# Angles by outer products, coefficients on GpSimd and a reordered preparation in a state-space plus gated-MLP kernel

### Which function is being tuned?

```python
dtA = A * dt[:, None]                                  # H x 64, complex
K = 2.0 * einsum('hn,hnl->hl', Cc * (exp(dtA) - 1) / A, exp(dtA[:, :, None] * arange(L))).real
y = causal_conv(x * mask, K) + x * mask * D[:, None]   # mask: position < length[b]
x = x + y * mask
gate = x @ W_gate.T + B_gate[ad] @ (A_gate[ad] @ x) * 0.5
up   = x @ W_up.T   + B_up[ad]   @ (A_up[ad] @ x) * 0.5
act  = silu(gate) * up
out  = x + act @ W_down.T + B_down[ad] @ (A_down[ad] @ act) * 0.5
```

### What was edited?

- The loads of the parameters and of the first two weight blocks, the constants, the two exponentials and the first steps on VectorE and TensorE move ahead of the branch (class `Shared`), and the stacked variant now stands directly behind it.
- The products of rate and step come from TensorE: an outer product of the rates (high and low parts) with a grid of steps writes 3 banks of angles and 3 of magnitudes, 128 x 512 each. VectorE reduces the angles from the banks, ScalarE takes sines and exponentials.
- The coefficients of K are computed by GpSimd in 17 steps, each waiting for the one before it. GpSimd also makes the LoRA masks; the four masked inputs of the first tile move from GpSimd to VectorE ("V").
- K's rows leave the banks in two whole copies (VectorE and ScalarE) and are stored by four DMAs.
- Ahead of K's sums TensorE transposes 2 weight blocks instead of 7; the other 9 stand in the plan behind them. B weights are loaded ahead of the third weight block, split in high and low parts while they are put in order (ScalarE, VectorE, GpSimd), and transposed in 18 jobs over four banks, moved by one instruction each, in turns on VectorE and ScalarE.
- From the fourth block on VectorE moves two of each four weight banks.

```diff
@@ -43,11 +43,17 @@
 RING = 3
 KINDS = 4
 JOB_BANKS = 4
-EARLY = 7
+EARLY = 2
 SLOTS = 2 * KINDS
-
-
-ANGLES, PACKED_E, TURNED_E, POWERS, PACKED_C = 7, 9, 13, 18, 32
+WAVES = 3
+ZONE = 4 * 2 * L * 4
+PRM = 26 * N * 4
+STAGE = SLOTS * L * 4
+
...
+    def sync(self, sp):
+        sem = self.sem
+        sp.dma_start(self.dt_raw[:, :], self.log_dt.rearrange("(h o) -> h o", o=1)).then_inc(sem("rates_in"), 16)
+        sp.dma_start(self.prm[:, 0, :], self.log_A_real).then_inc(sem("rates_in"), 16)
+        sp.dma_start(self.prm[:, 1, :], self.A_imag).then_inc(sem("rates_in"), 16)
+        sp.dma_start(self.ad_i[:, :], self.adapters.partition_broadcast(P)).then_inc(sem("adapters_in"), 16)
+        sp.dma_start(self.c_raw[:, :, :], self.C).then_inc(sem("params_in"), 16)
+        sp.dma_start(self.len_i[:, :], self.lengths.rearrange("(b o) -> b o", o=1)).then_inc(sem("params_in"), 16)
+        for fc in range(2):
+            for kind, (rows, size, src) in enumerate(self.turn_sources(fc, features(fc)[1])):
+                self.stage_load(sp, KINDS * fc + kind, rows, size, src)
+        sp.dma_start(self.d_all[:, :], self.D.partition_broadcast(P)).then_inc(sem("d_in"), 16)
...
+    def gpsimd(self, pool):
+        sem = self.sem
+        a, b = H * NA, H * NK
+        pool.iota(self.grid_f[:, 0:a], [[0, H], [NB, NA]], base=0, channel_multiplier=0,
+                  allow_small_or_imprecise_dtypes=True).then_inc(sem("grid"), 1)
+        pool.iota(self.grid_f[:, a:b], [[0, H], [1, NB]], base=0, channel_multiplier=0,
+                  allow_small_or_imprecise_dtypes=True).then_inc(sem("grid"), 1)
+        pool.wait_ge(sem("grid"), 1)
+        pool.affine_select(out=self.grid[:, 0:a], in_=self.grid_f[:, 0:a], compare_op=ALU.is_equal, fill=0.0, base=0,
+                           pattern=[[-1, H], [0, NA]], channel_multiplier=1).then_inc(sem("grid"), 1)
+        pool.wait_ge(sem("grid"), 2)
+        pool.affine_select(out=self.grid[:, a:b], in_=self.grid_f[:, a:b], compare_op=ALU.is_equal, fill=0.0, base=0,
+                           pattern=[[-1, H], [0, NB]], channel_multiplier=1).then_inc(sem("grid"), 1)
...
+        pool.memset(self.right[:, :], TWO_PI / 4).then_inc(sem("consts"), 1)
+        pool.memset(self.ident[:, :], 0.0).then_inc(sem("consts"), 1)
+        pool.wait_ge(sem("consts"), 8)
+        pool.affine_select(out=self.ident[:, :], in_=self.ident[:, :], compare_op=ALU.not_equal, fill=1.0, base=0,
+                           pattern=[[-1, P]], channel_multiplier=1).then_inc(sem("consts"), 1)
+        pool.iota(self.row_i[:, :], [[0, 1]], base=0, channel_multiplier=1).then_inc(sem("consts"), 1)
+        pool.iota(self.pos[:, :], [[1, L]], base=0, channel_multiplier=0,
+                  allow_small_or_imprecise_dtypes=True).then_inc(sem("consts"), 1)
...
+    def scalar(self, act):
+        sem = self.sem
+        act.wait_ge(sem("rates_in"), 48)
+        act.activation(self.dt_t[:, :], self.dt_raw[:, :], ACT.Exp).then_inc(sem("rates_exp"), 1)
+        act.activation(self.prm[:, 2, :], self.prm[:, 0, :], ACT.Exp).then_inc(sem("rates_exp"), 1)
+
+    def vector(self, dve):
+        sem = self.sem
+
+        def doubled(k):
+            return self.pack[:, k, :].rearrange("p (d n) -> p d n", n=N)
+
+        def both(ap):
+            return ap.unsqueeze(1).to_broadcast([H, 2, N])
+
+        dve.wait_ge(sem("rates_exp"), 2)
+        dve.tensor_scalar(doubled(0), both(self.prm[:, 1, :]), self.dt_t[:, 0:1], 1.0 / TWO_PI, ALU.mult, ALU.mult)\
+            .then_inc(sem("rate_step"), 1)
+        dve.tensor_scalar(doubled(1), both(self.prm[:, 2, :]), self.dt_t[:, 0:1], -1.0, ALU.mult, ALU.mult)\
+            .then_inc(sem("rate_step"), 1)
+        dve.wait_ge(sem("rate_step"), 2)
+        dve.tensor_copy(self.pack_hi[:, :, :], self.pack[:, 0:2, :]).then_inc(sem("rate_step"), 1)
+        dve.wait_ge(sem("rate_step"), 3)
+        dve.tensor_tensor(self.pack_lo[:, :, :], self.pack[:, 0:2, :], self.pack_hi[:, :, :].bitcast(F32),
+                          ALU.subtract).then_inc(sem("rate_step"), 1)
...
+    def tensor(self, pe):
+        sem = self.sem
+        pe.wait_ge(sem("rate_step"), 4)
+        pe.wait_ge(sem("grid"), 4)
+
+        def outer(bank, k, i, name):
+            part = self.grid[:, i * L:(i + 1) * L]
+            pe.matmul(bank[:, :], self.pack_hi[:, k, :], part, start=True, stop=False)
+            pe.matmul(bank[:, :], self.pack_lo[:, k, :], part, start=False, stop=True).then_inc(sem(name), 1)
+
+        outer(self.banks[0], 0, 0, "angles")
+        for i in range(WAVES):
+            outer(self.banks[4 + i], 1, i, "rates")
+        for i in (1, 2):
+            outer(self.banks[i], 0, i, "angles")
...
-            self.plan = weights[0:2] + [("K",), ("O", 0, 0), ("O", 0, 1), ("U", 0), ("B", 0), ("B", 1), weights[2],
-                                        ("U", 1), ("B", 2), ("B", 3), weights[3]] + \
-                [("O", n, o) for n, o in ((1, 0), (2, 0), (2, 1), (1, 1))] + [("A", 0), ("A", 1), ("T", 0), ("F",)] + \
-                [("C", 0), ("T", 1)] + blocks(4) + [("D", 0), ("U", 2), ("T", 2), ("C", 1)] + blocks(8) + \
-                [("D", 1), ("U", 3), ("T", 3), ("C", 2)] + blocks(12) + \
-                [("D", 2), ("C", 3), ("B", 16), ("B", 17), ("D", 3), ("R",)] + turned
+            def blocks(first, n):
+                return [("B", first + k) for k in range(n)]
+
+            w = weights
+            self.plan = [("O", 0), ("K",)] + blocks(0, 2) + [w[0]] + blocks(2, 2) + [("O", 1), w[1]] + blocks(4, 4) + \
+                [w[2], ("O", 2)] + blocks(8, 4) + [w[3]] + blocks(12, 4) + [("V", 0), ("V", 1)] + blocks(16, 2) + \
+                [("A", 0), ("A", 1), w[4], ("F",), ("U", 0), ("T", 0), ("U", 1), ("T", 1), ("C", 0), ("D", 0),
+                 ("V", 2), ("U", 2), w[5], ("T", 2), ("C", 1), ("D", 1), ("V", 3), ("X", 0), ("U", 3), w[6], ("T", 3),
+                 ("C", 2), ("D", 2), ("X", 1), ("C", 3), ("D", 3), w[7], ("X", 2), ("X", 3), w[8], ("R",)]
...
+    def mover(self, fc, kind):
+
+        if fc < self.solo:
+            return "moved", KINDS * fc + kind + 1
+        return ("moved" if kind < 2 else "moved_v"), \
+            (KINDS * self.solo if kind < 2 else 0) + 2 * (fc - self.solo) + kind % 2 + 1
...
+        for fc in range(2):
+            load_turn(fc, features(fc)[1], KINDS - 1)
+
+        if self.stacked:
+            for m, b in enumerate((self.B_gate, self.B_up)):
+                rows = b[0, window].rearrange("a (q i) r -> q a i r", i=RANK)
+                for part in (slice(0, EVEN), slice(EVEN, BQ)):
+                    sp.dma_start(self.stage_b[m][part], rows[part]).then_inc(sem(f"b_in{m}"), 16)
+            sp.dma_start(self.stage_bd[:], self.B_down[0, window].rearrange("a (p i) r -> p a i r", i=HQ))\
+                .then_inc(sem("b_in2"), 16)
+            for m, a in enumerate((self.A_gate, self.A_up)):
+                sp.dma_start(self.stage_a[:, m, :], a[0, window].rearrange("a r h -> (a r) h"))\
+                    .then_inc(sem(f"a_in{m}"), 16)
+        sp.dma_start(self.resid[:, :, :], self.x[:, 0:ht, :]).then_inc(sem("x_first"), 16)
+        sp.wait_ge(sem("padded"), self.PADDED)
+        sp.dma_start(self.kernel_dram.ap()[:, 0:PAD], self.zeros[:, :]).then_inc(sem("stored"), 16)
+        for fc in range(2, EARLY + 2):
+            load_turn(fc, P)
+
+        sp.wait_ge(sem("kernel_ready"), 1)
+        rows = self.kernel_dram.ap()[:, PAD:KROW].rearrange("(g j) (a b) -> j a g b", j=SUMS, b=NB)
+        for j in range(SUMS):
+            sums = self.k_sb[2 * NA * j:2 * NA * j + NA, :, :].rearrange("p o (g j b) -> p (o g) j b", j=SUMS, b=NB)
+            sp.dma_start(rows[j], sums[:, :, j, :]).then_inc(sem("stored"), 16)
+        load_turn(EARLY + 2, P)
         sp.wait_ge(sem("stored"), 16 * self.KERNEL_DMAS)
-        for j in range(ht):
+        for j in range(self.nx):
             load_toep(0, j, j)
+        for fc in range(EARLY + 3, FC):
+            load_turn(fc, P)
+            if fc == 7:
+                for j in range(nx, ht):
+                    load_toep(0, j, j)
...
+        pool.wait_ge(sem("d_in"), 16)
+        pool.affine_select(out=self.shared.d_at[:, :], in_=self.shared.d_all[:, :], compare_op=ALU.is_equal, fill=0.0,
+                           base=0, pattern=[[0, H // SUMS], [-2 * NA, SUMS]], channel_multiplier=1)\
+            .then_inc(sem("d_placed"), 1)
+        self.coefficients(pool)
         if self.stacked:
             pool.memset(self.wd_all[:, 1:FC, L + WROWS + 2 * RANK:], 0.0).then_inc(sem("cleared"), 1)
-            pool.memset(self.order_bd[0][:, :, GROUP - 1, :], 0.0).then_inc(sem("cleared"), 1)
-
-
-        pool.wait_ge(sem("consts"), self.CONSTS)
-        pool.wait_ge(sem("dve_step"), TURNED_E)
-        mag = self.powers[:, 2, :].rearrange("p (h k) -> p h k", k=NK)
-        pool.tensor_tensor(mag, self.packT[:, 1, :].unsqueeze(2).to_broadcast([P, H, NK]),
```

(267 more changed lines are left out.)

478 lines of the change are left out of this document (199 added, 279 removed).

### Where does the old version spend its time?

The page is one execution under the profiler, slowest core; times in us unless marked ns, Lnnn a source line. Parts: engine busy times, 40 slices in busy tenths (PEclk is TensorE's granted clock), DMA queues, the critical chain, the costliest instruction groups (busy, mean ns, idle before and its releaser), DMA issues.

```text
span 1069.8 us, 12980 instructions
## 1 busy us (share of the span) xinstructions
PE 1029.5 (96%) x4827; PEld 858.0 (80%) x4827; DVE 533.9 (50%) x725; ACT 418.8 (39%) x638; POOL 71.0 (7%) x61
## 2 busy tenths in 40 slices
PE   3688999999999999999999999999999999999998
PEld 3576888888888888888888888888888888888886
DVE  6877344464445444473445544374444645354333
ACT  4655333353235433353234533254332543244331
POOL 3600000010000100010000100001000100000000
PEclk9889999999999999999999999999999999999999
DMA  5921010020000200020100200001100201000001
GB/s 173 245 57 39 1 40 1 1 78 17 23 0 0 78 20 20 0 78 0 39 0 0 78 20 20 0 34 44 39 0 0 78 0 39 0 0 40 1 1 39
DMA packets 23172, 35.94 MB, mean 34 GB/s; under 512 B 4046, under 2 KB 11018, under 8 KB 22122
## 3 DMA queue, kind: packets, MB, share of 16 engines
q1 hardware_dynamic: 23146, 35.62, 11.0%
HBM read 27.14 MB, written 8.47 MB: 33 GB/s over the span
## 4 chain that ended last, share of the span: by engine, by line
PE 93%; DVE 2%; DMA 1%; ACT 1%; SPq 1%; issue 1%; ACTq 0%; DVEq 0%
PE ring L1255 17%; PE ring L1256 17%; PE ring L1254 17%; PE ring L1320 8%; PE down L1256 7%; PE down L1255 7%; PE down L1254 7%; PE td L1255 2%; PE td L1256 2%; PE td L1254 2%; PE ring L1284 1%; PE down L1375 1%; PE ring L1271 1%; DMA stage<-in_L_cond_W_gate 1%; PE down L1221 1%
## 5 line engine op out<-in xcount | busy, mean ns | idle before, releaser
L1254 PE MATMUL ring<-xT_hi,wgs_hi 128*128 128x512 f32 x704 | 277.2, 394 | 1.1 <-DVE silu L1074 0.6
L1255 PE MATMUL ring<-xT_lo,wgs_hi 128*128 128x512 f32 x704 | 274.2, 389 | 0.0
L1256 PE MATMUL ring<-xT_hi,wgs_lo 128*128 128x512 f32 x704 | 274.2, 389 | 0.0
L1074 DVE TENSOR_TENSOR silu<-silu,ring 128x512 f32<-128x512 f32 (+1 forms) x88 | 60.4, 687 | 260.8 <-PE ring L1320 256.0
L1254 PEld LDWEIGHTS ring<-xT_hi,wgs_hi 128*128 128x128 f32 x704 | 132.6, 188 | 29.0 <-DVE silu L1074 1.1
L1256 PEld LDWEIGHTS ring<-xT_hi,wgs_lo 128*128 128x128 f32 x704 | 132.1, 188 | 27.9
L670 ACT CAST act_hi<-silu 128x512 fp32r<-128x512 f32 (+1 forms) x88 | 54.6, 620 | 254.5 <-DVE silu L1074 254.5
L1255 PEld LDWEIGHTS ring<-xT_lo,wgs_hi 128*128 128x128 f32 x704 | 132.3, 188 | 26.7
L1254 PE MATMUL down<-wds_hi,act_hi 128*128 128x512 f32 (+1 forms) x352 | 137.6, 391 | 0.0
L1256 PE MATMUL down<-wds_hi,act_lo 128*128 128x512 f32 (+1 forms) x352 | 137.1, 390 | 0.0
L1255 PE MATMUL down<-wds_lo,act_hi 128*128 128x512 f32 (+1 forms) x352 | 137.1, 389 | 0.0
(11 more groups left out here) (183 smaller groups left out, 1171.3 us busy)
## 6 DMA issues: line engine op xcount, KB each, us to landing
toep<-kernel_rows SPq DMA_DIRECT2D x32, 256.0 KB, 3.6
x_in<-in_x SPq DMA_DIRECT2D x28, 256.0 KB, 3.3
out_x<-resid SPq DMA_DIRECT2D x7, 1024.0 KB, 4.5
stage<-in_L_cond_W_gate SPq DMA_DIRECT2D x10, 256.0 KB, 4.1
stage<-in_L_cond_W_up SPq DMA_DIRECT2D x10, 256.0 KB, 4.8
stage<-in_L_cond_W_down SPq DMA_DIRECT2D x10, 256.0 KB, 5.4
resid<-in_x SPq DMA_DIRECT2D x1, 1024.0 KB, 7.3
out_x<-resid SPq DMA_DIRECT2D x4, 256.0 KB, 2.2
```

The source lines that it names most:

```text
L1074: dve.tensor_tensor(silu, silu, self.bank(t, ("u", fc))[0:features(fc)[1], 0:tok], ALU.mult)\
L1254: pe.matmul(out, lh, rh, start=start, stop=False)
L1255: pe.matmul(out, lh, rl, start=False, stop=False)
L1256: return pe.matmul(out, ll, rh, start=False, stop=stop)
```

### How fast was the old version?

| what | us |
|---|---|
| median of 3 runs (lowest, highest) | 1072.48 (1072.23, 1075.15) |
| the profiled execution, its time | 1071.59 |
| the profiled execution, its span | 1069.8 |
| TensorE matmul busy in the span | 1029.5 (96%) |
| VectorE / ScalarE / GpSimd busy | 533.9 / 418.8 / 71.0 |

### What happened to the run time?

Change in run time: -0.74%.

| | median us | lowest to highest | ratio to before, 95% interval |
|---|---|---|---|
| before | 1073.05 | 1072.23 to 1075.41 | |
| changed | 1064.94 | 1063.62 to 1068.05 | 0.9926, 0.9908 to 0.9944 |

What follows compares the result with a forecast made beforehand. TensorE bounds the unchanged tile loop, so only the preparation moves: first gate product from 90.5 to 81.5 us, 9 us off 1072.5, gives 1063.5 us, between 1057 and 1070 (faster 0.85, within 0.3% 0.09, slower 0.06).

Steps and rivals of the forecast that it cites:

- the forecast's own sum: Preparation: 48 us of TensorE work from 32 to 34 us gives 80 to 82 us; with gaps, first gate product near 81.5.
- The sums come earlier: Preparation: K's sums, at 44.74 us before, estimated at 31 to 34 us with 512-wide arrays and coefficients on GpSimd.
- The first weight loads go out 5 to 6 us sooner: Start of the preparation: first weight load, issued at 9.90 us before, goes out some 5 to 6 us sooner ahead of the branch.
- A weight block behind the sums costs 2.5 us: Preparation: each block costs about 2.5 us of TensorE, estimated from 21.3 us for ten blocks; nine stand behind the sums.
- the 336 ns of the forecast: Weight blocks in the preparation: 12 transposes of 336 ns and the smaller ones make up a block's about 2.5 us.
- 48 us of TensorE work and 1 to 4 us of gaps behind the sums: Sums to first gate product: 48 of TensorE's 54.9 us remain, and 1 to 4 us of gaps put it near 81.5 us.
- the 7 of the forecast: Preparation ahead of K's sums: some 7 of TensorE's 54.9 us of work lie there in the new order.
- The loop over the tiles is left alone: From 90 us on: TensorE is busy for 974.59 of 980 us, and the change leaves that loop alone.
- The strongest case for slower: Preparation: GpSimd's chain holds the sums until about 45 us, preparation ends near 93 to 95 us, time 1076 us; slower 0.06.

### Why was the prediction right in its number, and where its steps missed?

The main cause of the 8.1 us: the convolution kernel's sums start 20.5 us earlier (24.23 us instead of 44.74), because their chain starts 9.3 us sooner and is 11.2 us shorter. 7.8 us of it go back behind the sums, where TensorE transposes nine weight blocks instead of four: the first product of the gate starts at 77.84 us instead of 90.52. Of these 12.7 us the tiles lose 4.4, by where their operands lie in SBUF, and the end of the program loses 1.2.

The forecast was 1063.5 us and the time is 1064.94. The direction and the path were right; that the number came so near is in part luck. The sums came about 8 us earlier than forecast, and what wasn't forecast took it back: 4.6 us more from the sums to the gate product, 4.4 us in the tiles, 1.2 us at the end. Nor does the forecast's own sum give its number: 80 to 82 us with no gap, and 1 to 4 us of gaps, are 81 to 86 us for the gate product, and the 81.5 us it went on with lie at the early end of that.

**The sums come earlier: right, but at 24.2 us and not at 31 to 34.** Two parts make the 20.5 us. K's chain starts 9.3 us sooner: the parameters are loaded ahead of the branch, and ScalarE waits for three loads only, so the first exponential runs at 3.34 us instead of 12.60. And it is 11.2 us shorter from there to the sums (20.9 instead of 32.1 us), which is seen in VectorE's rows. Before, with GpSimd's rows of the same time behind them:

```profile
32.95 5.03 DVE L924 TENSOR_TENSOR powers<-powers 128x1536 f32<-128x1536 f32 x1 [1.32 <-ACT powers L578]
38.01 1.64 DVE L927 TENSOR_TENSOR g_fac<-packT,powers 128x512 f32<-128x512 f32 x1
39.68 1.64 DVE L928 TENSOR_TENSOR powers<-packT,powers 128x512 f32<-128x512 f32 x1
41.36 1.65 DVE L929 TENSOR_TENSOR g_fac<-g_fac,powers 128x512 f32<-128x512 f32 x1
43.04 1.65 DVE L930 COPY powers<-powers 64x1024 f32<-64x1024 f32 x1
```

```profile
32.92 3.44 POOL L506 TENSOR_TENSOR powers<-powers 128x1536 f32<-128x1536 f32 x1 [11.15 <-ACT powers L578]
36.32 7.82 POOL L512 TENSOR_TENSOR x_mid<-resid,len_mask 128x512 f32<-128x512 f32 x4
```

Changed:

```profile
21.89 0.23 DVE L1083 COPY packT<-td 128x64 f32<-128x64 f32 x1 [3.09 <-PE td L1405]
22.15 1.23 DVE L1086 TENSOR_TENSOR trig<-trig,packT 128x1024 f32<-128x1024 f32 x1
23.41 0.77 DVE L1088 TENSOR_TENSOR g_fac<-trig 128x512 f32<-128x512 f32 x1
```

11.6 us of VectorE's steps behind the sine (four products and a copy) have become two products of 2.0 us behind the coefficients; 2.6 us of other products stand ahead, while GpSimd computes. VectorE is idle for 3.09 us before the first row: what the sums wait for is now GpSimd's last coefficient, at 21.3 us.

The rows also show one product at two prices: a 128x512 product takes 1.64 us before and 0.77 us now. Before, GpSimd was running products of 128x1536 and 128x512 at the same time, and VectorE's product of 5.03 us ended 1.6 us behind GpSimd's of 3.44. The Trainium skill (SBUF — State Buffer, section "SBUF: two separate sides") says that of a VectorE instruction with two SBUF inputs and a GpSimd instruction that reads SBUF, the one that starts first holds a shared port pair for its whole length and the other waits; by that rule the trace agrees, also inside the changed kernel, where two of GpSimd's coefficient steps take 1.32 and 1.18 us instead of 0.3 to 0.45 us beside VectorE's two products of 128x1024. Another 128x1536 product of VectorE took 1.76 us in the kernel before, so an estimate from these rows is that 5.9 of the 11.6 us were waits for GpSimd (5.03 against 1.76 us, and three times 1.64 against 0.77). No run took GpSimd's work alone away from the old chain, so how the 11.2 us divide between this and the smaller arrays isn't shown. The forecast gave 31 to 34 us for the sums without a price for the steps.

That the early start and the place of the coefficients matter was measured. With every load but the adapter numbers behind the branch's flag the sums came 3.0 us later and the kernel took 1069.31 us, 4.4 us more. With the coefficients on VectorE the sums came 2.8 us later and it took 1069.07 us, 4.1 us more. So a delay of 3 us at the sums costs some 3 to 5 us of time: the sums pace the preparation. The rate isn't fixed closer, as the first gate product came 1.5 us later in the one profiled execution and 4.8 us in the other.

**The first weight loads go out 5 to 6 us sooner: right (6.3, at 3.58 us instead of 9.90), and worth nothing.** With those loads alone put back behind the branch the kernel took 1063.21 us, no more than the 1064.94 of the change. TensorE has the outer products to do until 11 us, and then ScalarE doesn't empty the banks, since its copies stand behind K's sines and behind its wait of 2.29 us for their angles: TensorE waits 4.1 us for it.

**A weight block behind the sums costs 2.5 us: too much.** The forecast took the average of ten blocks of the kernel before, six of which stood ahead of the sums, where much of TensorE's work ran at half clock. A block is 13 transposes; the 336 ns of the forecast are the length of one alone, and they overlap. Before, at half clock (1.2 GHz), and in the changed kernel at the full 2.4 GHz (windows, with the granted clock third from last, and the transposes in them):

```profile
41.30:44.20 2.90, 2.88 (x13) 2.63 (x13) 2.83 (x3) 1.20 (x3) 2.84 (x2) 0.50 0.94 284
...
41.32 2.95 PE L1221 MATMUL down<-ident,stage 128*128 128x128 f32 x13 [5.30 <-DMA stage<-in_L_cond_W_gate]
```

```profile
63.60:65.10 1.50, 1.50 (x16) 1.50 (x15) 0.73 (x3) 1.32 (x3) 0.00 (x0) 1.00 0.00 0
...
63.58 1.54 PE L1397 MATMUL down<-ident,stage 128*128 128x128 f32 x13
```

The block took 2.95 us in the first and 1.54 us in the second. The Trainium skill (TensorE: Matmul & The Clock Gate, section "What's actually happening") names the same two levels. Before, TensorE had stood idle for 5.3 us ahead of its transposes. The changed kernel isn't free of this: its two blocks ahead of the sums took 2.53 and 2.92 us, and the sums themselves took about 2 us for each eight matmuls instead of 1.1. But its nine blocks behind the sums took 1.54 to 2.39 us, 15.8 us together where the forecast had 22.5.

The 7.8 us by which the stretch from the sums to the gate product grew add up so: the nine blocks take 8.8 us more than the four did (15.8 against 7.0), TensorE's other work there 2.4 us less, and the gaps are 1.4 us longer (11.0 against 9.6).

**48 us of TensorE work and 1 to 4 us of gaps behind the sums: less work, and gaps of 11 us.** From the sums to the gate product 53.6 us passed, with TensorE busy for 42.65. Ahead of the sums it was busy for 11.3 us and not for the 7 of the forecast, which left out the outer products. In the gaps it waited most for VectorE, 7.0 of 11.0 us:

```profile
PE ring L1440 <- DVE x_mid L1304: 3.8, 2, 2.1
...
PE down L1397 <- DMA stage<-in_L_cond_W_down: 1.8, 1, 1.8
PE ring L1423 <- DVE tl L1138: 1.7, 1, 1.7
PE ring L1423 <- issue: 1.3, 1, 1.3
```

The longest of these, 3.8 us, is for the masked inputs of the first tile, which the change itself moved from GpSimd to VectorE, behind VectorE's other steps; when GpSimd made them, TensorE had no wait for them. GpSimd is busy for only 3.25 us between 45 and 90 us. No run moved them back, so what that would give isn't shown.

Less work and more gaps than forecast give 53.6 instead of 49 us; with the sums 8 us earlier than forecast the gate product came at 77.84 and not at 81.5 us.

**The loop over the tiles is left alone: this failed.** Its instructions are, but the buffers moved, which the forecast had put at nothing, and xT, wgs, wds, act and low begin 32 bytes off a multiple of 128 bytes. A tile takes 124.03 instead of 123.46 us. Moving the same buffers by 32 bytes in the kernel before gave 124.00 us a tile and 1076.5 us in all; moving them by 96 in the changed kernel, back to multiples of 128, gave 123.40 us a tile and 1060.3 us. So the change is worth about 12.5 us, and its layout costs 4.7 of them.

**The strongest case for slower**, GpSimd's steps behind its fills holding the sums until 45 us, didn't come: the last of them ended at 21.3 us. GpSimd held TensorE's transposes of the coefficients for 0.6 us.

**The end of the program** was in no step. From the last matmul to the end it is 4.3 to 4.4 us in both runs with the kernel before's order of the two variants, and 5.6 to 7.0 us in all six with the new order. The trace of the changed kernel has 6 packets of instruction loads in the last microseconds and that of before has none, so the code behind the branch seems to be fetched late once the other variant lies in between. No run changed the order alone, so this stays an inference.

### What carries over to other kernels?

When a change moves buffers, compare a stretch that it doesn't touch before and after: here the place of the buffers was worth 4 us, about as much as moving 17 steps to another engine. Price TensorE work from rows at the clock that it will run at, since an average over a preparation with idle gaps holds both levels, and read the level from the same work's duration too: a clock of 1.00 stood over transposes that took 2.92 us. When two engines' elementwise steps overlap, look whether each takes longer than alone. Ask of each early load what its consumer waits for: the parameters of the longest chain paid, the weights, whose transposes then had to wait for ScalarE, didn't.

### What did the runs show of the hardware that was not expected?

- float32 matmuls of 128x512 with both operands from SBUF started 227 ns apart when the operands' buffers began at multiples of 128 bytes of the partition. With the buffers 32 or 64 bytes off, the first matmuls behind each LoRA product started 1 to 9 ns later each (for example 228, 233, 231), others of the same block still 227 apart. Which operand it is, and what sets 32 apart from 64, stays open: xT, wgs, wds, act and low were only moved together.
- VectorE's and ScalarE's durations in the tiles stayed the same to within a few ns (687 ns for the product with silu in both), so only TensorE was seen to feel the placement.
- Small steps of 32x64 to 32x128 took 0.31 to 0.45 us on GpSimd and 0.18 to 0.28 us on VectorE.
